# Reordering small TensorE and ScalarE work between scan steps of a selective-scan stage

### Which function is being tuned?

```python
def _mamba_layer(x, W_in, conv_w, conv_b, W_x, W_dt, b_dt, A_log, Dvec, W_out):
    xz = jnp.einsum('bld,ed->ble', x, W_in)
    u, z = jnp.split(xz, 2, axis=-1)                     # D_INNER = 256 channels each
    u = _silu(_causal_conv1d(u, conv_w, conv_b))
    x_dbl = jnp.einsum('bld,rd->blr', u, W_x)
    dt, Bm, Cm = jnp.split(x_dbl, [DT_RANK, DT_RANK + D_STATE], axis=-1)   # 8, 16, 16
    dt = jax.nn.softplus(jnp.einsum('blr,dr->bld', dt, W_dt) + b_dt)
    A = -jnp.exp(A_log)
    y = _selective_scan(u, dt, A, Bm, Cm, Dvec)          # h = exp(dt*A)*h + dt*B*u;  y = sum_n h*C
    y = y * _silu(z)
    return jnp.einsum('bld,od->blo', y, W_out)
```

### What was edited?

TensorE: the accumulations of steps 4 and 5 are issued one step later (4 at step 8, 5 and 6 at step 9, nothing at step 7), and the second subtraction goes from step 9 to step 8, ahead of the second step-size matmul. ScalarE: the low rounding goes from behind the softplus of step 9 to the end of step 8, and the first copy of the gate from step 11 to step 10 (in steps 10 and 11 the decays of 13 and 12 stand ahead of it).

```diff
-                GATED = (11, 12)
+                GATED = (10, 12)
...
-                ADDED = [[-2], [-1], [], [0], [1], [2], [3], [4], [5], [6], [7], [8], [9], [10], [11, 12], [13]]
+                ADDED = [[-2], [-1], [], [0], [1], [2], [3], [], [4], [5, 6], [7], [8], [9], [10], [11, 12], [13]]
...
                                 if n in DT:
+                                    if n == DT[1]:
+                                        subtract(V, 1)
                                     steps_of(V, n - DT[0])
                                     if n == DT[0]:
                                         subtract(V, 0)
-                                if n == SOFT:
-                                    subtract(V, 1)
                                 if n == GATE[1]:
                                     gate(V, 1)
...
                                 if n == DT[1]:
                                     steps_in(V, 1)
+                                    round_low(V)
                                 if n == SOFT:
                                     soft(V)
-                                    round_low(V)
```

### What does the profiler show before the change?

One profiled execution on the slowest core, in us unless ns is written; L12 is line 12 of the kernel. 1 busy time (PEld: TensorE's weight loads), 2 busy tenths in 40 slices (PEclk: granted clock), 3 DMA queues, 4 the chain that ended last, 5 costly groups with the idle time before them and its releaser, 6 DMA issues. The chain is left out here.

```text
span 2199.1 us, 42567 instructions
## 1 busy us (share of the span) xinstructions
PE 2040.0 (93%) x14462; PEld 1553.1 (71%) x14463; DVE 1495.0 (68%) x2769; ACT 1192.7 (54%) x2374; POOL 1443.6 (66%) x957
## 2 busy tenths in 40 slices
PE   6999999999999988998998889898789999999998
PEld 5777546999999735655565555565554489999994
DVE  6777575333333469999999999999975833333335
ACT  4665322222222249999999898989833232222222
POOL 6776003777676319999999998999950057767660
PEclk9999999999999989999999999999999999999999
DMA  8000100000000422322232232332234000000004
GB/s 298 1 0 1 39 1 10 26 25 24 25 25 24 109 73 88 97 99 96 98 97 100 97 97 89 98 97 98 88 125 152 0 22 25 24 25 25 24 23 118
DMA packets 72343, 141.93 MB, mean 65 GB/s; under 512 B 9979, under 2 KB 43773, under 8 KB 70054
## 3 DMA queue, kind: packets, MB, share of 16 engines
q1 hardware_dynamic: 63142, 121.87, 16.9%
q0 software_dynamic: 9088, 18.63, 2.9%
HBM read 123.82 MB, written 16.65 MB: 64 GB/s over the span
## 5 line engine op out<-in xcount | busy, mean ns | idle before, releaser
L2205 POOL TENSOR_TENSOR m_seen<-m_state,experts 128x1024 f32<-128x1024 f32 x256 | 599.2, 2361 | 56.7 <-DVE m_state L2259 51.9
L2259 DVE TENSOR_TENSOR_SCAN m_state<-experts,ps 128x512 f32<-128x512 f32 x448 | 540.2, 1235 | 0.6 <-PE ps L1764 0.6
L1781 PE MATMUL ps<-ident,m_seen 128*128 128x128 f32 x2048 | 279.1, 281 | 36.8 <-POOL m_seen L2205 36.8
L1781 PEld LDWEIGHTS ps<-ident,m_seen 128*128 128x128 f32 x2048 | 243.4, 145 | 75.6 <-POOL m_seen L2205 54.9
L1986 ACT ACTIVATE experts<-delta,experts 128x512 f32<-128x512 f32 x448 | 291.6, 714 | 1.0 <-DVE delta L2285 0.5
L1495 POOL COPY f_weights<-experts 128x1898 f32 x142 | 252.4, 1777 | 23.6 <-issue 23.2
L1325 PE MATMUL ps<-zu,f_weights 128*128 128x128 f32 x1988 | 242.8, 276 | 2.9 <-issue 1.2
L1325 PE MATMUL first_up_ps<-f_xT,f_weights 128*128 128x128 f32 x1988 | 242.8, 276 | 2.9 <-issue 1.1
L1325 PEld LDWEIGHTS first_up_ps<-f_xT,f_weights 128*128 128x128 f32 x1988 | 233.1, 192 | 6.7 <-issue 5.8
L1325 PEld LDWEIGHTS ps<-zu,f_weights 128*128 128x128 f32 x1988 | 233.1, 192 | 6.7 <-issue 5.8
L2239 DVE TENSOR_TENSOR ps<-m_delta_u,ps 128x512 f32<-128x512 f32 x286 | 193.4, 676 | 13.5 <-PE ps L1739 13.1
(11 more groups left out here) (403 smaller groups left out, 3938.9 us busy)
## 6 DMA issues: line engine op xcount, KB each, us to landing
experts<-m_rows SPq DMA_DIRECT2D x144, 512.0 KB, 3.7
experts<-in_experts SPq DMA_DIRECT2D x17, 1461.0 KB, 18.4
tokens<-f_rows SPq DMA_DIRECT2D x8, 512.0 KB, 4.4
f_rows<-expert_out SPq DMA_DIRECT2D x8, 512.0 KB, 7.0
f_cols<-expert_out SPq DMA_DIRECT2D x8, 512.0 KB, 7.2
out<-X SPq DMA_DIRECT2D x4, 512.0 KB, 3.2
X<-in_x SPq DMA_DIRECT2D x4, 448.0 KB, 5.5
f_xin<-tokens,f_take POOLq DMA_INDIRECT x71
```

The lines of the kernel that those rows point to most:

```text
L1781: mm = pe.matmul(Y[:, i // 2, at:at + P], seen[:, n % SEEN, h, i * P:(i + 1) * P], ident[:], is_transpose=True, start=(n == 0 and at == 0) ...
L2205: pool.tensor_tensor(seen[:, n % SEEN], state[:, n % RING], c_rep[:, Q % C_RING, n % C_GROUP, :].unsqueeze(1).to_broadcast([P, HALF, SEG]) ...
L2259: dve.tensor_tensor_scan(state[:, n % RING, h, :], decay_, drive_, before_, ALU.mult, ALU.add).then_inc(s_state, 1)
```

### How fast was the old version?

| | value |
|---|---|
| median of 3 runs | 2201.29 us (2200.85 to 2201.75) |
| the profiled execution's own time | 2200.85 us |
| its span in the trace | 2199.1 us |
| mean granted TensorE clock | 0.977 of full speed |
| PE busy over the span | 2040.0 us (93%) |
| DVE busy | 1495.0 us (68%) |
| ACT busy | 1192.7 us (54%) |
| POOL busy | 1443.6 us (66%) |
| from 1200 to 1250 us, inside the scan stage: PE, DVE, ACT, POOL busy | 43.25, 49.76, 45.16, 46.91 of 50 us |

### What was predicted before the run?

VectorE was taken to hold the scan stage. Six waiting units, each 0.58 and up to 0.3 us more, made 3.5 to 5.3 us, some hidden; 3 us added to 2201.3 gave about 2204.3 us, between 2199.5 and 2209.

### What happened to the run time?

New time over old: 1.0060, so slower.

The changed kernel took 2214.35 us (median of 4 runs, 2214.02 to 2220.20) against 2201.28 us: ratio 1.0060, 95% interval 1.0044 to 1.0077, about 13 us slower. The prediction was 2204.3 us, in a range up to 2209.

What follows compares the result with a forecast made beforehand.

Steps and rivals of the forecast that it cites:

- The later accumulations only fill TensorE's step 9: TensorE, accumulations issued one step later: they only fill its step 9; no cost was put in the sum.
- The subtraction ahead of the matmul makes ScalarE up to 0.3 us late per unit: TensorE, second step-size matmul behind the subtraction: ScalarE may get the second half 0.3 us late, ahead of step 12's decays.
- The gate copy ahead of the decays costs 0.58 us in each waiting unit: ScalarE, before the decays of step 12: the copy lengthens VectorE's wait from 0.42 to about 1.0 us in waiting units.
- this give-back: VectorE's other waits behind step 12 shrink when it comes later, hiding some of the 3.5 to 5.3 us.
- Only 6 units have no room: VectorE's wait for the decays of step 12: 6 units already wait, 4.9 us together, and only these pay.
- the other kind: Units where the decays of step 12 are ready 1.0 us before the scan, which hides the gate copy.
- The low rounding only trades places with the softplus: ScalarE, low rounding issued earlier: it only trades places with the softplus; no cost was put in the sum.

### Why was the prediction wrong?

The direction was right and the size was not: 3 us slower was forecast, with 0.35 for slower by over 0.2%, and 13 us slower (ratio 1.0060) was measured, outside the range. The main cause of the measured outcome is that TensorE comes late with the second step-size matmul of a unit and with what stands behind it: ScalarE's wait for the step-size matmuls grew from 4.9 us to 21.9 us over the scan stage. VectorE, which holds the stage, pays for it in two places. It waits for ScalarE's decays of step 12 (4.9 us before, 12.9 after), and it waits at steps 9 to 11, mostly for what TensorE delivers (0.6 us before, 8.9 after). All its waits together grew by 11.9 us, and the time from the first scan to the last by 11.7. Two moves make TensorE late, each in its own way: the later accumulations lower its clock, and the subtraction stands ahead of the matmul.

- **The later accumulations only fill TensorE's step 9.** This step failed; the prediction put it at nothing. They also empty step 7, and behind it the granted clock falls to 1.2 GHz: with the accumulations alone moved, 105 us of the scan stage ran at 1.2 GHz, before 54. In one unit of the changed kernel the second step-size matmul took 2.07 us instead of 1.12 and an accumulation 1.91 instead of 1.04. With transposes that nothing needs put into step 7 of the changed kernel, the clock came back (67 us at 1.2 GHz) and the kernel took 1.0024 times the kernel before, where the change without them took 1.0046 on the same chip. The prediction left TensorE's durations as they were; the one that it showed, 1.40 us for a step-size matmul, already held a fall of the clock while it ran; the same matmul took 1.12 us in the next unit.
- **The subtraction ahead of the matmul makes ScalarE up to 0.3 us late per unit.** The mechanism was right and what it costs was too small. How 0.3 us follows was not worked out: by the prediction's own rows the matmul would start 0.86 us later. Moved alone, with the low rounding, it cost a ratio of 1.0018, 4 us (interval 1.0001 to 1.0035), and VectorE's first to last scan took 813.1 us instead of 806.3. In 8 of the units TensorE stood 8.7 us, 1.1 each, before the subtraction. ScalarE's waits for the matmul grew from 4.9 to 10.0 us, which is 0.4 each over the 14 units of that stretch, so the mean was near the term. But it was charged to six units, at step 12 alone, as 1.8 us at most. VectorE's waits there grew by 0.8 us; those for the rows of B that TensorE spreads grew by 3.6, which the sum did not hold. In the full change, with the second subtraction put behind the matmul, the ratio was 1.0022 instead of 1.0046.
- **The gate copy ahead of the decays costs 0.58 us in each waiting unit.** This was the main term of the sum, and as a cost it failed. Alone it made the wait at step 12 3.5 us longer, as worked out, but the ratio was 0.9995 (0.9983 to 1.0007): VectorE's waits for the rows of B from TensorE fell by 3.8 us. The prediction named this give-back and took too little of it.
- **Only 6 units have no room.** It counted the units in which VectorE already waited, and let the other kind hide its 1.0 us. With the gate copy alone that held: 7 units waited. In the full change ScalarE waited up to 3.0 us for one step-size matmul, and VectorE then waited for these decays in 14 units. Both are needed for that: with the gate copy put back alone it was 9 units and 5.8 us, and the loss showed at steps 9 to 11 instead (10.9 us).
- **The low rounding only trades places with the softplus.** It was never moved by itself, so this stays untested. With the change GpSimd waited 4.4 us in 10 units for the softplus, which it did not before; what that costs is not known, and with only the order changed it was 1.6 us in 4 units.

The two costs do not seem to be each a fixed amount. The low clock alone left the time as it was (1.0003), though ScalarE's wait grew to 12.5 us; the order alone cost 1.0018; both together 1.0034, and with the gate copy 1.0046 and 1.0060 on two chips. The intervals of these ratios are too wide to tell 1.0034 from the sum of the first two. The scans of the profiled executions, one for each kernel, fall into three groups that point the same way: 806 to 807 us before, with the gate copy alone and with the accumulations alone; 812 to 813 with the order alone, or with either the order or the clock put right; 818 to 820 with both. (The two traces of the changed kernel are 1.5 us apart, 818.0 and 819.5.) How much of the loss is the gate copy's is open: the scans without it took 817.9 us, but the ratios with it are higher by 0.0012 and 0.0026, 3 and 6 us, and their intervals overlap.

"TensorE: Matmul & The Clock Gate" of the Trainium skill, section "HAM oscillation — how this bites in real kernels", describes a kernel that falls to the low clock again and again, once in each round of its loop while it waits for a transfer, and pays for it in each. The trace agrees that the fall comes back: here in most units, from step 7 to 8. Two things differ. No wait for a transfer stood before it (in the unit whose lines are shown at the end no wait of TensorE was over 0.55 us), and the low clock was not paid for by itself: 105 us at 1.2 GHz left the time at 1.0003 as long as nothing else made TensorE late.

### What carries over to other kernels?

Work that is moved away from a step leaves a hole there as well as a heap where it goes: for TensorE, look in the windows view whether the granted clock still holds behind the hole, and take its durations at the clock that will be granted there. An instruction that waits for another engine should not be put ahead of one whose result that same engine wants next; count everything that then queues behind it. Where a slack of 1 us hides a delay, two moves that draw on it must be priced together, not one by one. And a wait that grows may only have come from another place, as with the gate copy: add up all waits of the engine that holds the stage before a cost is read from one of them.

### What did the runs show of the hardware that was not expected?

The clock fell with no long pause in front of it. In the changed kernel the last TensorE work before the fall, from its timeline, was:

```profile
1141.13 0.63 PE L1764 MATMUL ps<-ident,experts 128*128 128x128 f32 x4 [0.55 <-DVE m_state L2259]
1142.31 1.09 PE L1721 MATMUL ps<-experts,dt_w 9*128 9x512 f32 x2 [0.55 <-DVE X L2272]
1143.33 0.39 PE L1715 MATMUL ps<-m_parts,minus 32*32 32x512 bf16 x1
1144.24 0.61 PE L1739 MATMUL ps<-m_parts,m_spread 96*128 96x512 bf16 x1 [0.53 <-DVE m_state L2259]
```

Three waits of 0.53 to 0.55 us, and the last of these matmuls was already slower (0.61 instead of 0.39 us), though the stage keeps TensorE about nine tenths busy (674.72 of 750 us). Where an accumulation of 1.04 us stood, about 1 us in 50, decided whether the low clock held for 54 or for more than 100 us of the 750. And added work made the kernel faster: the transposes at step 7, 8 more matmuls in each of 16 units, took the ratio from 1.0046 to 1.0024.
